# Attentions of 16 heads: the batch three on enters the first dense products, the values come ahead of the second scores, the halves come first

## What was changed

For the attentions of 16 heads alone (`step_16` of each engine). TensorE: `x_turn` is for batch b + 3 and comes behind the second slot, `dense` is for b + 3 and comes last in the step, `values` comes ahead of the second slot. ScalarE: the high halves of b + 2 come first in the step, `u_keep` and `o_keep` come ahead of `x_keep` (now of b + 3) and of the second exponential. VectorE: `q_masked` (a2) comes ahead of the first maximum, the low halves right behind it and ahead of the division; `mask_any` is for b + 3 behind the second maximum, `normalise` and `mask_keep` for b + 4 at the end. All three programs of steps begin one step earlier.

```diff
 # VectorE, step_16
+                    if masked and there(b, 2):
+                        q_masked(b + 2, u)
                     if there(b, 0):
                         following(b, u, 0)
                     if own and there(b, -3):
                         finish(b - 3, v)
-                    if masked and there(b, 2):
-                        mask_any(b + 2, u)
-                    if there(b, -2):
-                        divide(b - 2, u, 0, MOMENTS if b < B else LN)
-                    if not own and there(b, -3):
-                        statistics(b - 3)
-                    if masked and there(b, 2):
-                        q_masked(b + 2, u)
-                    if there(b, 1):
-                        following(b, u, 1)
                     if masked and there(b, 2):
                         k_low(b + 2, u)
                         v_bias(b + 2, u)
                         q_low(b + 2, u)
                     elif there(b, 2):
                         lows(b + 2, u)
-                    if b >= -1 and there(b, 3):
-                        normalise(b + 3, v)
-                        if masked:
-                            mask_keep(b + 3, v)
+                    if there(b, -2):
+                        divide(b - 2, u, 0, MOMENTS if b < B else LN)
+                    if not own and there(b, -3):
+                        statistics(b - 3)
+                    if there(b, 1):
+                        following(b, u, 1)
+                    if masked and there(b, 3):
+                        mask_any(b + 3, v)
                     if masked and there(b, 2):
                         mask_rows(b + 2, u)
+                    if b >= -2 and there(b, 4):
+                        normalise(b + 4, u)
+                        if masked:
+                            mask_keep(b + 4, u)
                     low_of_weights(dve, m, split, b)
...
-                over_steps(dve, step, -2, B + (3 if NH == 1 else 2))
+                over_steps(dve, step, -3 if NH == 1 else -2, B + (3 if NH == 1 else 2))
 # ScalarE, step_16
                     if there(b, 2):
-                        x_keep(b + 2, u)
+                        highs(b + 2, u)
                     if there(b, 0):
                         exp(b, u, 0)
                     if there(b, 1):
                         k_keep(b + 1, v, 0)
-                    if masked and there(b, 2):
-                        k_high(b + 2, u)
-                        q_high(b + 2, u)
-                    elif there(b, 2):
-                        highs(b + 2, u)
+                    if there(b, -1):
+                        u_keep(b - 1, 0)
+                    if there(b, -2):
+                        o_keep(b - 2, u)
+                    if there(b, 3):
+                        x_keep(b + 3, v)
                     if there(b, 0):
                         exp(b, u, 1)
-                    if there(b, -2):
-                        o_keep(b - 2, u)
-                    if there(b, -1):
-                        u_keep(b - 1, 0)
                     if there(b, 2):
                         q_keep(b + 2, 0)
                     high_of_weights(act, m, split, b)
...
-                    over_steps(act, step_16, -2, B + 3)
+                    over_steps(act, step_16, -3, B + 3)
 # TensorE, step_16
                     if there(b, 0):
                         slot(b, u, 0)
-                    if there(b, 2):
-                        x_turn(b + 2, u)
-                    if there(b, 0):
                         less_maximum(b, 0)
                     if own and there(b, -3):
                         route(b - 3, v)
...
                         turn_back(b - 2, 0)
                     if there(b, 1):
                         stack(b + 1, v, True, 0)
-                    if there(b, 2):
-                        dense(b + 2, u)
+                    if there(b, -1):
+                        values(b - 1, v, 0)
                     slot(b, u, 1)
+                    if there(b, 3):
+                        x_turn(b + 3, v)
+                    if there(b, -2):
+                        o_turn(b - 2, u)
                     if there(b, 0):
                         less_maximum(b, 1)
-                    if there(b, -2):
-                        o_turn(b - 2, u)
-                    if there(b, -1):
-                        values(b - 1, v, 0)
                     if there(b, 2):
                         stack(b + 2, u, False, 0)
                     if there(b, -2):
                         project(b - 2, u)
+                    if there(b, 3):
+                        dense(b + 3, v)
...
-                    over_steps(pe, step_16, -2, B + 3)
+                    over_steps(pe, step_16, -3, B + 3)
```

## What the kernel has to compute

```python
x = x + _L0_xattn_ref(_layernorm(x), ctx, ctx, ...)                # a0: 16 heads of 8
x = x + _L0_ffn_ref(_layernorm(x), ...)
x = x + _L1_xattn_ref(_layernorm(x), ctx, ctx, ...)                # a recurrence
x = x + _L1_ffn_ref(_layernorm(x), ...)                            # a1: self-attention, 16 heads of 4, then experts
x = x + _L2_xattn_ref(_layernorm(x), ctx, ctx, mask, ...)          # a2: 16 heads of 8, masked
x = x + _L2_ffn_ref(_layernorm(x), ...)
x = x + _L3_xattn_ref(_layernorm(x), ctx, ctx, ...)                # a3: 32 sub-heads
x = x + _L3_ffn_ref(_layernorm(x), ...)

# each 16-head attention:
q, k, v = split(Q @ Wq + bq), split(K @ Wk + bk), split(V @ Wv + bv)
scores = einsum('bhsd,bhtd->bhst', q, k) / sqrt(d)
scores = where(mask, scores, NEG)                                  # a2 alone
out = einsum('bhst,bhtd->bhsd', softmax(scores), v)
return merge(out) @ Wo + bo
```

## Baseline

| | |
|---|---|
| median of three runs | 2019.64 us (2018.82 to 2021.23) |
| the profiled execution | 2018.82 us, its span in the trace 2017.0 us |
| busy share of the span | PE 83%, DVE 65%, PEld 64%, ACT 63%, POOL 25% |
| first maximum of a 16-head attention (L354) falls, about | a0 40 to 230 us, a1 685 to 875 us, a2 1100 to 1350 us |

### One profiled run, no edit

How to read it: one execution, slowest core, us unless ns; L and a number is a source line. 1 busy time by engine, 2 the same in 40 slices (tenths; PEclk the granted TensorE clock), 3 DMA queues, 4 the chain that set the end, 5 groups by cost and what they waited for, 6 DMA issues and landing times. The chain is left out here.

```text
span 2017.0 us, 67844 instructions
## 1 busy us (share of the span) xinstructions
PE 1676.7 (83%) x27632; PEld 1293.2 (64%) x27632; DVE 1311.1 (65%) x3420; ACT 1261.4 (63%) x2248; POOL 505.5 (25%) x734
## 2 busy tenths in 40 slices
PE   2999767765577699969997999986779999996898
PEld 2888656663233588856775666653457777775887
DVE  3788467776522567654445787767668888886565
ACT  2899334443222588838995666655657887872898
POOL 1122134444300422217885111111120000003000
PEclk9999768887699799979998999999989999996999
DMA  7000000000000100000000000000020000000000
GB/s 292 16 3 3 1 1 1 2 2 1 1 4 3 64 3 3 3 2 2 1 2 1 2 2 2 2 2 1 1 85 3 3 3 3 3 3 1 13 18 18
DMA packets 10003, 29.11 MB, mean 14 GB/s; under 512 B 2122, under 2 KB 6619, under 8 KB 8548
## 3 DMA queue, kind: packets, MB, share of 16 engines
q1 hardware_dynamic: 9268, 21.95, 2.9%
q10 hardware_dynamic: 432, 2.83, 0.4%
HBM read 22.68 MB, written 2.10 MB: 12 GB/s over the span
## 5 line engine op out<-in xcount | busy, mean ns | idle before, releaser
L354 DVE TENSOR_REDUCE a_mx<-a_s 128x8 f16<-128x1024 f32 x320 | 390.7, 1221 | 147.5 <-PE a_s L676 146.6
L516 ACT ACTIVATE big<-a_s 128x1024 f32<-128x1024 f32 x256 | 262.2, 1024 | 66.9 <-PE a_s L690 66.3
L690 PE MATMUL a_s<-negident,a_mx 128*128 128x128 f16 x2560 | 198.6, 221 | 0.0
L236 POOL COPY a_vx<-a_v 128x128 f32<-128x128 f32 (+1 forms) x128 | 35.4, 277 | 649.2 <-issue 612.4
L690 PEld LDWEIGHTS a_s<-negident,a_mx 128*128 128x128 f16 x2560 | 159.6, 100 | 22.5 <-issue 0.2
L1288 POOL TENSOR_TENSOR m_h_lo<-m_h,m_h_hi 128x512 f16<-128x512 f32 x128 | 145.6, 1158 | 54.4 <-ACT m_h_hi L1276 32.8
L676 PE MATMUL a_s<-a_kst,a_qst 32*128 32x128 f16 x2560 | 128.6, 218 | 26.3 <-ACT big L516 21.9
L704 PE MATMUL a_o<-big,a_vx 128*32 128x128 f32 x4096 | 138.4, 276 | 0.0
L676 PEld LDWEIGHTS a_s<-a_kst,a_qst 32*128 32x128 f16 x2560 | 74.6, 93 | 88.3 <-issue 60.2
L1313 DVE SCALAR_TENSOR_TENSOR x_all<-m_z_ps,m_wgt_s,x_all 128x128 f32<-128x128 f32 x256 | 72.1, 344 | 90.8 <-PE m_z_ps L1244 90.4
L684 PE MATMUL a_s<-a_qst,a_kst 32*128 32x128 f16 x2560 | 127.8, 218 | 0.7 <-DVE a_mx L354 0.6
(11 more groups left out here) (353 smaller groups left out, 5439.8 us busy)
## 6 DMA issues: line engine op xcount, KB each, us to landing
pool<-in_e_w SPq DMA_DIRECT2D x2, 2048.0 KB, 10.0
ctxT<-in_ctxT ACTq DMA_DIRECT2D x1, 2048.0 KB, 9.3
x_all<-in_x SPq DMA_DIRECT2D x4, 512.0 KB, 12.6
pool<-in_m_w SPq DMA_DIRECT2D x2, 1024.0 KB, 5.9
pool<-in_z_wa SPq DMA_DIRECT2D x1, 2048.0 KB, 7.9
pool<-in_z_wb SPq DMA_DIRECT2D x1, 2048.0 KB, 12.4
out<-z_o SPq DMA_DIRECT2D x32, 64.0 KB, 1.5
mats<-in_mats SPq DMA_DIRECT2D x1, 1472.0 KB
```

What stands on the lines that cost most here:

```text
L354: dve.tensor_reduce(mx[:, p % 2, :], s_ps[:, pair(p)].rearrange("p i j t -> p (i j) t"), AX.X, ALU.max).then_inc(mx_ready, 1)
L516: act.activation(pr[:, u if NH == 1 else p // 2, pair(p)], s_ps[:, pair(p)], ACT.Exp, scale=scale).then_inc(p_ready, 1)
L690: last = pe.matmul(s_ps[:, i, j, :], mx[:, p % 2, 4 * n + j:4 * n + j + 1].broadcast_to([P, P]), m["negident"][:], start=False, stop=True, ...
```

## Forecast, written ahead of the run

The prediction took TensorE to bound all three stages. Its terms, 14 us in a2, 4 in a0 and 3 in a1 less 1 for filling pipelines, summed to 20 us, so 1999.6; it predicted 1999.5 us, range 1989 to 2012.

## Timing with the edit

Faster: a run takes 1.2% less time than it did.

The median went from 2020.43 us (4 runs) to 1995.89 us (4 runs, 1991.61 to 1998.58): 24.5 us less, a ratio of 0.9878 with a 95% interval of 0.9861 to 0.9895. The profiled execution took 1991.61 us.

The account below looks back on a forecast made before the run.

Parts of the forecast that it names:

- the wait that was to win most: In a2, TensorE's stacked q waits for VectorE's low half of q, about 0.35 us a batch.
- a2's term: In a2, waits before the stacked q and first dense product shrink: 0.45 to 0.55 us for each of 32 batches, 14 taken.
- it looks just covered: In a2, the dense product's wait for the mask's row behind the second maximum, the new tight place; so 14 us taken.
- a0's term: In a0, less wait of second scores for copied k and fewer f32/f16 changes: 0.1 to 0.15 us a batch, 4 us.
- the change can only win back what TensorE loses between products: All stages: no product is added or removed, so gains come only from TensorE's losses between products, mostly in a2.
- fewer changes between f32 and f16 products: In a0, values ahead of the second slot; counted within the 0.1 to 0.15 us a batch.
- a1's term: In a1, a gain by the same pattern as a0: 3 us.
- The cost of filling the pipelines: One more step to fill each of three pipelines, about 1 us lost in all.
- The way to end slower: ScalarE's early high halves delay TensorE 0.3 us in 64 a0/a1 batches, half a2's gain lost: about 2031 us; slower 0.12.

## Looking back

### Why the prediction was right, and where its terms were off

The forecast was 20 us less, 1999.5 us; measured were 24.5 us less, 1995.89 us. That TensorE sets the time was right, and so was the wait that was to win most. Its terms for the three stages, 14, 4 and 3 us, measured 10.9, 9.9 and 6.2 in the profiled executions. That the sum came out close is in part luck, since one term was too large and two too small.

**The main cause, the largest single part: in a2 the stacked q no longer waits for VectorE.** The forecast named this wait, 0.35 us a batch. It is 0.36: from the values' start to the stacked q was 1.37 us, and 1.02 us suffice. With nothing but the low half of q made ahead of that of k, the old kernel took 2007.7 us instead of 2024.3, and a2 shrank by 10.8 us; the whole change shrinks it by 10.9. The rest of those 16.6 us lies outside of a2, where nothing was changed.

**a2's term, 14 us forecast, was 10.9.** The step that failed was "it looks just covered", of the dense products' wait for the mask's row behind the second maximum. The forecast counted about 0.2 us a batch as won there, read from a batch in which weights are split; most batches lost 0.15. It gave turned x a share in that wait, but turned x was there long before: in both kernels the dense products start 0.15 us behind the mask's row. The wait only changed its place, and is 0.21 us a batch now: 0.36 + 0.15 - 0.21 = 0.30 us won, and 0.31 measured. It can't simply be moved away: with the row made ahead of the maximum the wait vanished, but VectorE fell behind and the turn-back waited instead; the time was 1996.1 us, the same.

**a0's term, 4 us forecast, was 9.9.** The forecast had 0.1 to 0.15 us a batch, mostly the second scores' wait for the copied k; the batch lost 0.22. Its step that failed was that the change can only win back what TensorE loses between products: TensorE was busy 158.22 of 160 us there, which leaves 0.06 us a batch, and the rest of the 0.22 lay in time that counts as busy.

- The wait for the copied k is 0.06 us: two more products of 0.11 us, put ahead of those scores in the old kernel, made the batch 0.055 us longer.
- One passage between shapes of weights fewer is 0.11 us. a0's step had six between its three shapes (128 x 128, 32-row scores, 128 x 32 values) and now has five, since the values go straight into the scores. Four bf16 products put between the two, one passage more, took 0.33 us instead of their 0.22; this was timed once.
- The first dense product takes 0.39 us behind the f32 projection, where it took 0.44 behind f16 products. These 0.05 us are read from the traces alone.

Together they make 0.22 us. The Trainium skill, in TensorEngine Tiling (Array Packing), section Key Properties, says that changing the tiling mode drains TensorE. This case's traces agree so far as such a change cost 0.11 us; that it is a drain, no run shows. The forecast's "fewer changes between f32 and f16 products" is the last of the three, and the smallest. Another 3 us come in a0's first two batches; that was not forecast, and about 1.6 of them are this one execution's: another with the same steps in a0 took 6.16 us for the first batch instead of 4.45, and a0 was 8.2 us shorter than before instead of 9.9.

**a1's term, 3 us forecast, was 6.2.** In mid-stage it is small, 0.06 us a batch. The wait for the copied k is gone (0.09 us: the two extra products, 0.11 us, made this batch only 0.02 us longer), but the projection of a1 has 64-row weights, a fourth shape, so that no passage is saved, and behind it the first dense product takes 0.05 us longer than behind the stacked k. Over half of the gain is the first batch and eight batches with split weights, in which the router's product no longer waits for its copied input; this was read from the two traces and not tried apart.

**The cost of filling the pipelines, 1 us forecast, was not seen.** Outside of the three stages the span changed by 0.2 us.

**The way to end slower did not come.** ScalarE's high halves ahead of the first exponential do delay the copied k, but the values stand in between and cover it: with them put back behind the second scores, and ScalarE's copy of their result with them, TensorE waited 0.7 us and more a batch and the kernel took 2067.8 us. So the values' new place is what makes the other moves affordable.

### What to carry to other kernels

Where an engine runs a fixed order, look first for the one operation whose input ends just before it starts, and ask whether its maker can simply do it earlier in its own order: here one swap was worth as much in its stage as reordering three engines. Busy time is not all work: in a0 TensorE was 99% busy, and three quarters of what its batch lost lay in passages between shapes and types of products that count as busy, so the order of small products is worth planning. Work that hangs on nothing recent belongs ahead of the product that waits for the longest chain. A wait that is taken off one engine by moving work on a busy second engine can come back elsewhere, so count the mover's slack in its fullest step, not in the mean one.

### What the runs showed of the hardware

- A passage of TensorE between weights of 128 x 128 and 32-row weights cost 0.11 us beyond the spacing of the products (four bf16 products, 0.22 us by spacing, took 0.33).
- The first f32 product behind f16 ones of the same shape took 0.44 us, where one straight behind another f32 product took 0.39, and one behind the 128 x 32 values 0.49.
- From f32 to f16 products of one shape there was no gap: the turn-back took 0.45 us to the f16 stacked k, 4 x 0.11.
- An f16 product started 0.05 to 0.06 us behind the end of the ScalarE copy or VectorE result that it waited for; the f32 dense products 0.15 us behind the mask's row, the f32 turn-back 0.10 us behind the residual sum.
